# Vision-tower kernel with a routed feed-forward: expert numbers read once, rest weights copied by ScalarE, overlapping channel halves

## The chip, the cores and the metric

One core of a Trainium2 chip runs the whole kernel in one launch. The metric is the device time of that core in microseconds (us), the median over runs. Engine names follow the profile: PE is TensorE, DVE is VectorE, ACT is ScalarE, POOL is GpSimd, SP is SyncE, which only issues DMAs here.

## The reference

The input is 64 images of 64x64x3 and a class token of 192 channels. What is computed:

```python
h = patches(x) @ tok_W + tok_b            # 16x16 patches, 16 tokens per image
h = concat([cls_tok, h], axis=1)          # (64, 17, 192): 1088 tokens
h = h + attention(layernorm(h))           # 12 heads of 16, quantised, log-softmax in integers
xt = layernorm(h)                         # the part that matters here
logits = xt @ Ws + bs                     # 8 experts
route, p = argmax(softmax(logits)), max(softmax(logits))
g = xt @ W1[route] + b1[route]            # 192 -> 768
y = gelu(g) @ W2[route] + b2[route]       # 768 -> 192
out = h + p * y                           # float32
```

## The kernel before, in words

The first part (patches, layer norm, attention, projection, routing) is not touched by the change except for the order of the last few DVE instructions of the routing. The changed stage is the routed feed-forward, the last 110 us.

The routing gives every token a slot in a list sorted by expert. Slots are grouped in units of 64, a unit belongs to one expert, and a step handles two units (128 slots). There are 12 steps (`STEPS`), numbered t = 0 to 11. The expert of every unit stands as an integer in `unit_expert`; `table_ready` says that it is written. Tokens of steps 0 and 1 (`BY_PE`) are gathered by matmuls with one-hot matrices `to_slot[i]` (`fill_slots`); the others go through DRAM (`slots`): POOL scatters rows, SP reads them back in two transfers (`slots_in0`, `slots_in1`).

All weights lie in SBUF. A step needs the weights of two experts chosen at run time, so engines read the expert number from `unit_expert` into a register (`expert_of`, line 307) and address the weights with it. The even unit reads `w1_sb` and `w2_sb` directly by PE; for the odd unit ACT copies the expert's weights into a small buffer (`w1_odd`, `w2_odd`). The 192 input channels are more than the 128 rows of PE: `w1_sb` has channels 0 to 127 for all 768 hidden columns, and `w1_rest` has the 64 channels 128 to 191, hidden half a = 0 in partitions 0 to 63 and half a = 1 in partitions 64 to 127. DVE copies the rest weights of both units into `w1_ends` (`weight_ends`, two copies of 128x384). For the transposed tokens to have the last 64 channels in both partition halves, `normalise` writes them a second time (columns 192 to 255 of `xg_n`).

Per step t the engines do:
- DVE: `normalise(t)` (two instructions, line 1272), `weight_ends(t)` (line 1282), `hidden_bias(t)` (four additions of b1 out of PSUM, line 1293), `finish(t)` (two additions of b2, line 1302, then line 1308, which makes the output row).
- PE: `turn_tokens(t)` (two transposes, L720), `first_product(t)` (8 matmul records with `w1_ends`, L734, then those with `w1_sb` and `w1_odd`, L739 and L741), `turn_hidden(t)` (six transposes, L749), `second_product(t)` (L761, L763).
- ACT: `tokens_out(t)` (L1573), `first_weights(t)` (L1587), `second_weights(t)` (L1593), `gelu(t)` (L1580).
- POOL: `store(t)`, an indirect DMA of the output rows (L449).

The order is written out by hand, engine by engine. In the steady part (t from 3) the loops are

```python
# PE                          # DVE                         # ACT
turn_hidden(t)                weight_ends(t + 1)            gelu(t)
turn_tokens(t + 2)            hidden_bias(t + 1)            tokens_out(t + 2)
first_product(t + 1)          finish(t)                     first_weights(t + 2)
second_product(t)             normalise(t + 3)              second_weights(t + 1)
```

Semaphores tie them: `xg_ready` (normalised tokens, for `turn_tokens`), `w1_ends_ready` and `w1_odd_ready` (for `first_product`), `g_ready` (for `turn_hidden`), `h_ready` (for `second_product`), `g2_psum` (for `finish`). A register is read by a sequencer in program order; the engine named with a q (DVEq, ACTq, PEldq) is that sequencer.

Of the kernel before, what the change touches and what calls it, by code (L numbers as in the profile page):

```python
# [7 lines left out]
ALU = mybir.AluOpType  # L8
# [30 lines left out]
def vit_tower(nc, x, cls_tok, tok_w, tok_b, w_qkv, b_qkv, w_proj, b_proj, ws, bs, w1, b1, w2, b2, out):  # L39
# [31 lines left out]
    with ExitStack() as ctx:  # L71
# [69 lines left out]
        xg_n = [part(area_a, o + 256 * i, [256]) for i in range(2)]  # L141
        o += 2 * 256
# [187 lines left out]
        def _(sp):  # L330
# [128 lines left out]
        def _(pe):  # L459
# [255 lines left out]
            def turn_tokens(t):  # L715
                pe.wait_ge(xg_ready, 2 * t + 2)
                if t >= 1:
                    pe.wait_ge(xgt_ready, t)
                for c in range(2):
                    mm = pe.transpose(ps[:, XT_BANK, c * 128:(c + 1) * 128],  # L720
                                      xg_n[t % 2][:, c * 128:(c + 1) * 128], ident[:, :])
                mm.then_inc(xgt_psum, 1)

            def first_product(t):
                k = t % 2
                even = expert_of(pe, t, 0)
# [4 lines left out]
                for u in range(2):  # L731
                    for a in range(2):
                        rows = slice(a * REST, (a + 1) * REST)
                        pe.matmul(ps[unit(u), 2 * k + a, 0:FH], xg_t[k][rows, 1, unit(u)],  # L734
                                  w1_ends[k][rows, u, :], start=True, stop=False)
                pe.wait_ge(w1_odd_ready, t + 1)
                for a in range(2):
                    half = slice(a * FH, (a + 1) * FH)
                    pe.matmul(ps[unit(0), 2 * k + a, 0:FH], xg_t[k][:, 0, unit(0)], w1_sb[:, even, half],  # L739
                              start=False, stop=True)  # L740
                    pe.matmul(ps[unit(1), 2 * k + a, 0:FH], xg_t[k][:, 0, unit(1)], w1_odd[k][:, half],  # L741
# [11 lines left out]
            def second_product(t):  # L753
                k = t % 2
                even = expert_of(pe, t, 0)
# [14 lines left out]
            pe.wait_ge(w1_in, 48)  # L770
# [24 lines left out]
        def _(v):  # L795
# [469 lines left out]
            v.tensor_scalar(unit_expert[:, :], te_idx[:, :], float(E - 1), None, ALU.min).then_inc(table_ready, 1)  # L1265

            def normalise(t):
# [3 lines left out]
                for to, at in ((slice(0, C), slice(0, C)), (slice(C, 256), slice(128, C))):  # L1271
                    v.tensor_scalar(xg_n[t % 2][:, to], xg[:, t, at], xg[:, t, COL_MEAN:COL_MEAN + 1],
                                    xg[:, t, COL_RSTD:COL_RSTD + 1], ALU.subtract, ALU.mult).then_inc(xg_ready, 1)

            def weight_ends(t):

                k = t % 2
                e = [expert_of(v, t, u) for u in range(2)]
                if t >= 2:
                    v.wait_ge(g1_psum, 2 * (t - 1))  # L1280
                for u in range(2):
                    v.tensor_copy(w1_ends[k][:, u, :], w1_rest[:, e[u], :]).then_inc(w1_ends_ready, 1)  # L1282

            def hidden_bias(t):

                k = t % 2
                e = [expert_of(v, t, u) for u in range(2)]
# [8 lines left out]
            def finish(t):  # L1296

                k = t % 2
                e = [expert_of(v, t, u) for u in range(2)]
# [17 lines left out]
            v.wait_ge(w1_in, 48)  # L1317
# [329 lines left out]
```

## Time and profile before

| | us |
|---|---|
| median of 3 runs | 277.24 |
| lowest and highest | 277.18, 281.9 |
| the profiled execution | 281.55 |
| its span, first to last instruction | 279.5 |
| busy PE, DVE, ACT, POOL | 188.4, 189.9, 132.6, 36.9 |

The profiled execution has 2.05 us outside its span and is 4.31 us longer than the median, close to the highest run. No engine is busy for the whole span, so what matters is which engine waits for which at each turn. The granted clock of PE is 0.781 on average; PE runs at one of two levels, 1.2 and 2.4 GHz.

### The profile page before, as it was taken

Reading aid. Unit: us, or ns where it says so; the run is one execution under the profiler, and the core shown is the slowest. Engines: PE = TensorE matmul, PEld = TensorE weight load, DVE = VectorE, ACT = ScalarE, POOL = GpSimd, SP = SyncE. Lnnn points to the kernel's source line nnn. Section 1 sums busy time; section 2 is a strip of 40 time slices with the busy share of each in tenths; the row PEclk is TensorE's granted clock in tenths of the full one; section 3 lists DMA queues with packets and bytes.
Section 4 is the critical chain, followed back from the end, with each engine's and each line's share of the span. In section 5 each row is a group of like instructions: output and inputs, shape, how many; then the busy total and the mean of one; then the engine's idle time right before and its main releaser. Section 6 shows DMA issues by size and latency. Waiting matters only on the chain.

```text
span 279.5 us, 4516 instructions
## 1 busy us (share of the span) xinstructions
PE 188.4 (67%) x1491; PEld 139.1 (50%) x1491; DVE 189.9 (68%) x488; ACT 132.6 (47%) x174; POOL 36.9 (13%) x60
## 2 busy tenths in 40 slices
PE   3699719699899442679152095869786677866680
PEld 3599714366889331669122084354443344442460
DVE  0297667699699899997798883764644565464541
ACT  1367262955887999931362002562534414244210
POOL 8201021000000000000000337211011110011111
PEclk9999995979655555555555579998979889798997
DMA  6979999000000000000296002410000000000000
GB/s 252 340 237 339 219 328 282 3 0 2 0 1 2 0 0 0 2 0 2 100 361 276 0 17 83 136 41 14 4 13 15 15 0 1 18 14 14 14 3 5
DMA packets 14966, 22.03 MB, mean 79 GB/s; under 512 B 1151, under 2 KB 13120, under 8 KB 14560
## 3 DMA queue, kind: packets, MB, share of 16 engines
q1 hardware_dynamic: 12576, 19.31, 21.8%
q0 software_dynamic: 992, 1.69, 1.9%
q10 hardware_dynamic: 1376, 0.75, 1.1%
q8 instruction: 12, 0.20, 0.3%
q14 instruction: 10, 0.08, 0.1%
HBM read 18.86 MB, written 3.24 MB: 79 GB/s over the span
## 4 chain that ended last, share of the span: by engine, by line
PE 46%; DVE 23%; ACT 15%; issue 6%; DMA 4%; DVEq 3%; POOL 1%; ACTq 0%; POOLq 0%
PE ps L761 9%; PE ps L739 8%; PE ps L561 7%; PE ps L508 5%; DMA area_d<-in_L_tok_W_dram 4%; PE ps L734 4%; PE ps L642 3%; ACT area_d L1492 3%; DVEq L307 3%; PE ps L609 2%; ACT area_c L1412 2%; DVE area_c L321 2%; ACT area_c L1416 2%; DVE area_a L1302 2%; DVE small L934 1%
## 5 line engine op out<-in xcount | busy, mean ns | idle before, releaser
L1293 DVE TENSOR_TENSOR area_a<-ps,area_d 64x384 f32<-64x384 f32 x48 | 26.7, 555 | 22.7 <-PE ps L741 21.4
L761 PE MATMUL ps<-w_sb,area_a 128*64 x144 | 28.1, 348 | 3.1 <-ACT area_a L1580 2.7
L1580 ACT ACTIVATE area_a<-ps 128x768 f32<-128x768 f32 x12 | 9.7, 810 | 42.8 <-PE ps L749 42.6
L763 PE MATMUL ps<-area_c,area_a 128*64 128x192 f32 x144 | 28.1, 348 | 0.0
L561 PE MATMUL ps<-area_c,w_t 96*96 96x512 bf16 (+1 forms) x108 | 22.4, 375 | 8.3 <-DVE area_c L928 8.3
L761 PEld LDWEIGHTS ps<-w_sb,area_a 128*64 128x64 f32 x144 | 21.2, 149 | 11.6 <-issue 8.7
L739 PE MATMUL ps<-w_sb,area_a 128*64 x48 | 23.3, 618 | 0.3 <-ACT area_a L1587 0.3
L449 POOL DMA_INDIRECT out_dram<-area_a x12 | 11.7, 972 | 88.0 <-DVE area_a L1308 88.0
L741 PE MATMUL ps<-area_a 128*64 128x384 f32 x48 | 23.3, 618 | 0.0
L625 PE MATMUL ps<-identb,area_a 96*102 96x96 bf16 x128 | 12.4, 288 | 15.9 <-ACT area_d L1492 13.7
L763 PEld LDWEIGHTS ps<-area_c,area_a 128*64 128x64 f32 x144 | 21.2, 149 | 0.0
L561 PEld LDWEIGHTS ps<-area_c,w_t 96*96 96x96 bf16 x108 | 12.1, 141 | 18.0 <-DVE area_c L928 9.0
L625 PEld LDWEIGHTS ps<-identb,area_a 96*102 96x102 bf16 x128 | 11.5, 203 | 16.8 <-ACT area_d L1492 14.0
L1302 DVE TENSOR_TENSOR area_a<-ps,area_c 64x192 f32<-64x192 f32 x24 | 8.5, 355 | 15.2 <-PE ps L763 14.8
L734 PE MATMUL ps<-area_a 64*64 64x384 f32 x96 | 11.2, 532 | 11.3 <-DVE area_a L1282 7.3
L508 PE MATMUL ps<-area_d,area_a 128*128 128x192 f32 x96 | 17.1, 328 | 1.6 <-DMA area_d<-in_L_tok_W_dram 1.6
L1424 ACT ACTIVATE area_a<-ps,small 96x512 f32<-96x512 f32 (+1 forms) x18 | 10.9, 649 | 11.6 <-PE ps L561 11.6
L508 PEld LDWEIGHTS ps<-area_d,area_a 128*128 128x128 f32 x96 | 15.4, 190 | 1.9 <-issue 1.8
L1587 ACT COPY area_a<-w_sb 128x768 f32 x12 | 10.0, 831 | 11.9 <-DVE unit_expert L1265 9.5
L609 PE MATMUL ps<-area_c,area_a 96*119 96x102 bf16 x128 | 13.5, 304 | 1.8 <-DVE area_c L321 1.7
L1282 DVE COPY area_a<-w_rest 128x384 f32 x24 | 9.2, 426 | 7.4 <-issue 7.4
L609 PEld LDWEIGHTS ps<-area_c,area_a 96*119 96x119 bf16 x128 | 13.0, 219 | 2.2 <-DVE area_c L321 2.2
(240 smaller groups left out, 434.5 us busy)
## 6 DMA issues: line engine op xcount, KB each, us to landing
w_sb<-in_L_ffn_W_dram SPq DMA_DIRECT2D x6, 768.0 KB, 11.5
area_a<-in_x_dram SPq DMA_DIRECT2D x2, 1536.0 KB, 10.3
w_sb<-in_L_ffn_W_dram SPq DMA_DIRECT2D x1, 3072.0 KB, 13.7
area_d<-in_L_ffn_b_dram SPq DMA_DIRECT2D x1, 3072.0 KB, 14.8
w_rest<-in_L_ffn_W_dram SPq DMA_DIRECT2D x2, 768.0 KB, 18.2
slots<-area_c SPq DMA_DIRECT2D x1, 1176.0 KB, 6.7
area_a<-slots SPq DMA_DIRECT2D x1, 784.0 KB, 4.9
area_c<-in_L_ffn_b_dram SPq DMA_DIRECT2D x1, 768.0 KB, 7.8
```

Source lines behind the costliest of these rows:

```text
L449: pool.indirect_dma_start(out=out_rows, out_offset=bass.IndirectOffsetOnAxis(ap=slot_row[:, t:t + 1], axis=0), in_=y_out[k], in_offset=Non ...
L508: mm = pe.matmul(ps[:, 4 + j % 2, 0:C], x_t[j % 2][:, k, :], tokw_sb[:, k, :], start=k == 0, stop=k == KC - 1)
L561: mm = pe.matmul(ps[0:HALF, bank, col:col + b - a], w_t[:, k, c * HALF:(c + 1) * HALF], x_part[0:HALF, q, k, a:b], start=n == 0, stop=n == 5)
L609: mm = pe.matmul(ps[0:R, G // 2, (G % 2) * 2 * M + g * M:(G % 2) * 2 * M + (g + 1) * M], qmask[0:HALF, g, b, :], k_exp[0:HALF, g, b, :, :] ...
L625: mm = pe.transpose(bank_b(5 + n % 3)[0:M, (b - b0) * HALF:(b - b0 + 1) * HALF], v_exp_t[0:HALF, g, b, :, :], identb[0:HALF, 0:HALF])
L734: pe.matmul(ps[unit(u), 2 * k + a, 0:FH], xg_t[k][rows, 1, unit(u)], w1_ends[k][rows, u, :], start=True, stop=False)
L739: pe.matmul(ps[unit(0), 2 * k + a, 0:FH], xg_t[k][:, 0, unit(0)], w1_sb[:, even, half], start=False, stop=True)
L741: pe.matmul(ps[unit(1), 2 * k + a, 0:FH], xg_t[k][:, 0, unit(1)], w1_odd[k][:, half], start=False, stop=True).then_inc(g1_psum, 1)
L761: pe.matmul(ps[unit(0), Y_BANK, 0:C], h_t[k][:, f, unit(0)], w2_sb[:, even, f, :], start=f == 0, stop=f == FC - 1)
L763: mm = pe.matmul(ps[unit(1), Y_BANK, 0:C], h_t[k][:, f, unit(1)], w2_odd[k][:, f, :], start=f == 0, stop=f == FC - 1)
L1293: v.tensor_tensor(g_sb[k][unit(u), a * FH:(a + 1) * FH], ps[unit(u), 2 * k + a, 0:FH], b1_rows[unit(u), e[u], a * FH:(a + 1) * FH], ALU.ad ...
L1302: v.tensor_tensor(y_b[k][unit(u)], ps[unit(u), Y_BANK, 0:C], b2_rows[unit(u), e[u], :], ALU.add).then_inc(y_b_done, 1)
```

## The change

It does four things. (1) `expert_of` is gone: DVE and ACT read both expert numbers of a step with one call (`experts_of`) and keep them in registers until the step's last use; PE reads the even expert once, in `first_product`, and keeps it for `second_product`. DVE's reads for step t+2 stand between `finish(t)` and `normalise(t+3)`. (2) `weight_ends` leaves DVE; ACT makes the two copies in `first_weights`, ahead of the copy into `w1_odd`, one step earlier than DVE did. `first_weights(1)` moves ahead of `tokens_out(1)`. (3) The hidden half a = 0 uses `w1_sb` for channels 0 to 127 and the rest for 128 to 191; half a = 1 uses `w1_sb` for channels 64 to 191 and the rest for 0 to 63. The transposes take the overlapping column ranges 0 to 127 and 64 to 191, and `normalise` is one instruction. The weight load is four DMAs in place of three, with the same bytes. (4) The one-hot matrices of step 1 are made after `unit_expert` in place of before.

```diff
-        def expert_of(engine, t, u):
-            return bass.ds(engine.value_load(unit_expert[0:1, 2 * t + u:2 * t + u + 1], min_val=0, max_val=E - 1), 1)
+        END_ROWS = (slice(REST, 128), slice(0, REST))
+        def experts_of(engine, t):
+            _, values = nc.values_load_multi_w_load_instructions(unit_expert[0:1, 2 * t:2 * t + 2], engines=[engine],
+                                                                 min_val=0, max_val=E - 1)
+            return [bass.ds(e, 1) for e in values]
...
-            sp.dma_start(w1_sb[:, :, :], w1[:, 0:128, :].rearrange("e d f -> d e f")).then_inc(w1_in, 16)
             for a in range(2):
-                sp.dma_start(w1_rest[a * REST:(a + 1) * REST, :, :],
-                             w1[:, 128:C, a * FH:(a + 1) * FH].rearrange("e d f -> d e f")).then_inc(w1_in, 16)
+                half = slice(a * FH, (a + 1) * FH)
+                sp.dma_start(w1_sb[:, :, half], w1[:, a * REST:a * REST + 128, half].rearrange("e d f -> d e f")).then_inc(w1_in, 16)
+                sp.dma_start(w1_rest[END_ROWS[a], :, :],
+                             w1[:, 128 * (1 - a):128 * (1 - a) + REST, half].rearrange("e d f -> d e f")).then_inc(w1_in, 16)
...
             def turn_tokens(t):
-                pe.wait_ge(xg_ready, 2 * t + 2)
+                pe.wait_ge(xg_ready, t + 1)
...
-                                      xg_n[t % 2][:, c * 128:(c + 1) * 128], ident[:, :])
+                                      xg_n[t % 2][:, a * REST:a * REST + 128], ident[:, :])
...
             def first_product(t):
-                even = expert_of(pe, t, 0)
+                even = even_of[t] = bass.ds(pe.value_load(unit_expert[0:1, 2 * t:2 * t + 1], min_val=0, max_val=E - 1), 1)
...
             def second_product(t):
-                even = expert_of(pe, t, 0)
+                even = even_of.pop(t)
...
-            for i in range(BY_PE):
+            def one_hot(i):
                 for j in range(NT):
                     v.tensor_scalar(to_slot[i][:, j, :], slot_idx[:, :], 128.0 * i, n9[1][:, j:j + 1], ALU.add,
                                     ALU.is_equal).then_inc(to_slot_ready, 1)
+            one_hot(0)
...
             v.tensor_scalar(unit_expert[:, :], te_idx[:, :], float(E - 1), None, ALU.min).then_inc(table_ready, 1)
+            one_hot(1)
...
             def normalise(t):
-                for to, at in ((slice(0, C), slice(0, C)), (slice(C, 256), slice(128, C))):
-                    v.tensor_scalar(xg_n[t % 2][:, to], xg[:, t, at], xg[:, t, COL_MEAN:COL_MEAN + 1],
-                                    xg[:, t, COL_RSTD:COL_RSTD + 1], ALU.subtract, ALU.mult).then_inc(xg_ready, 1)
-            def weight_ends(t):
...
-                    v.tensor_copy(w1_ends[k][:, u, :], w1_rest[:, e[u], :]).then_inc(w1_ends_ready, 1)
+                v.tensor_scalar(xg_n[t % 2], xg[:, t, 0:C], xg[:, t, COL_MEAN:COL_MEAN + 1],
+                                xg[:, t, COL_RSTD:COL_RSTD + 1], ALU.subtract, ALU.mult).then_inc(xg_ready, 1)
...
+            for t in range(2):
+                experts[t] = experts_of(mybir.EngineType.DVE, t)
             v.wait_ge(xg0_ready, 1)
             normalise(0)
             v.wait_ge(xg0_ready, 2)
             normalise(1)
-            weight_ends(1)
             slot_rows(0, BY_PE)
             v.wait_ge(b1_in, 16)
             hidden_bias(0)
-            weight_ends(2)
             hidden_bias(1)
-            weight_ends(3)
+            for t in range(2, 4):
+                experts[t] = experts_of(mybir.EngineType.DVE, t)
...
             normalise(5)
+            experts[4] = experts_of(mybir.EngineType.DVE, 4)
             for t in range(3, STEPS):
                 if t + 1 < STEPS:
-                    weight_ends(t + 1)
                     hidden_bias(t + 1)
                 finish(t)
+                if t + 2 < STEPS:
+                    experts[t + 2] = experts_of(mybir.EngineType.DVE, t + 2)
                 if t + 3 < STEPS:
                     normalise(t + 3)
...
             def first_weights(t):
-                odd = expert_of(act, t, 1)
+                k = t % 2
+                experts[t] = experts_of(mybir.EngineType.Activation, t)
                 if t >= 2:
                     act.wait_ge(g1_psum, 2 * (t - 1))
-                act.copy(w1_odd[t % 2], w1_sb[:, odd, :]).then_inc(w1_odd_ready, 1)
+                for u in range(2):
+                    act.copy(w1_ends[k][:, u, :], w1_rest[:, experts[t][u], :]).then_inc(w1_ends_ready, 1)
+                act.copy(w1_odd[k], w1_sb[:, experts[t][1], :]).then_inc(w1_odd_ready, 1)
...
             tokens_out(0)
+            first_weights(1)
             tokens_out(1)
-            first_weights(1)
```

## Rows read from the trace of the kernel before

**Rows 1.** The page's part 2, granted PE clock in 40 slices of the span.
```profile
PEclk9999995979655555555555579998979889798997
```

**Rows 2.** Busy time by stretch: PE, PEld, DVE, ACT, POOL (instructions), clock, DMA share, GB/s.
```profile
204.00:213.70 9.70, 7.20 (x48) 3.88 (x49) 4.69 (x11) 3.31 (x5) 0.97 (x1) 0.82 0.03 10
213.70:221.50 7.80, 5.60 (x51) 3.33 (x51) 4.77 (x11) 2.83 (x5) 0.97 (x1) 1.00 0.04 13
221.50:230.60 9.10, 7.14 (x48) 3.69 (x49) 4.49 (x11) 2.75 (x5) 0.96 (x1) 0.81 0.04 12
```

**Rows 3.** PE's waits from 175 us on: us in total, times, longest.
```profile
PE ps L720 <- DVE area_a L1272: 9.4, 8, 1.2
PE ps L734 <- DVE area_a L1282: 7.3, 7, 1.3
...
PE ps L739 <- ACT area_a L1587: 0.3, 1, 0.3
```

**Rows 4.** The chain of waits through one turn (start us, us, what).
```profile
219.01 0.41 DVE area_a L1308
219.41 0.28 DVE area_a L1272 x2
219.73 0.30 DVEq L307
...
220.47 0.09 DVE area_a L1282
...
220.94 0.45 DVE area_a L1282
...
221.49 1.15 PE ps L734 x8
```

**Rows 5.** The timeline of that turn, of all engines.
```profile
219.34 0.60 DVE L1272 TENSOR_SCALAR area_a<-area_a 128x192 f32<-128x192 f32 x2
220.00 0.44 PE L720 MATMUL ps<-ident,area_a 128*128 128x128 f32 x2 [1.13 <-DVE area_a L1272]
221.11 0.83 ACT L1587 COPY area_a<-w_sb 128x768 f32 x1 [0.27 <-issue]
221.85 1.15 ACT L1593 COPY area_c<-w_sb 128x1152 f32 x1
228.24 0.81 ACT L1580 ACTIVATE area_a<-ps 128x768 f32<-128x768 f32 x1 [5.24 <-PE ps L749]
```

**Rows 6.** Line 307 in the whole span: count, duration in ns least/median/most.
```profile
L307 DVEq TENSOR_LOAD <-unit_expert x72: 297/301/555, 168.9 to 270.5; - x72
L307 DVEq FUSED_REGOPS  x72: 190/190/206, 169.5 to 270.9; - x72
L307 PEldq TENSOR_LOAD <-unit_expert x24: 297/307/495, 171.9 to 268.9; - x24
L307 PEldq FUSED_REGOPS  x24: 151/151/165, 172.5 to 269.3; - x24
```

**Rows 7.** The chain of waits at the start of the stage.
```profile
163.81 3.75 DVE area_a L1258 x18
...
168.44 0.44 DVE unit_expert L1265
168.90 0.56 DVEq L307
...
171.77 0.44 PE ps L720 x2
172.21 1.87 PE ps L708 x10
...
174.75 0.88 PE ps L734 x8
```

**Rows 8.** The chain at step 1, and at the last first product.
```profile
186.94 0.41 issue
...
262.27 2.34 issue
```

More of the change, by code:

```diff
@@ L140, in vit_tower @@
         o = STEPS * PAYW
-        xg_n = [part(area_a, o + 256 * i, [256]) for i in range(2)]
-        o += 2 * 256
+        xg_n = [part(area_a, o + C * i, [C]) for i in range(2)]
+        o += 2 * C
         xg_t = [part(area_a, o + 256 * i, [2, 128]) for i in range(2)]
@@ L715, in turn_tokens @@
             def turn_tokens(t):
-                pe.wait_ge(xg_ready, 2 * t + 2)
+                pe.wait_ge(xg_ready, t + 1)
                 if t >= 1:
                     pe.wait_ge(xgt_ready, t)
-                for c in range(2):
-                    mm = pe.transpose(ps[:, XT_BANK, c * 128:(c + 1) * 128],
-                                      xg_n[t % 2][:, c * 128:(c + 1) * 128], ident[:, :])
+                for a in range(2):
+                    mm = pe.transpose(ps[:, XT_BANK, a * 128:(a + 1) * 128],
+                                      xg_n[t % 2][:, a * REST:a * REST + 128], ident[:, :])
                 mm.then_inc(xgt_psum, 1)
+            even_of = {}
             def first_product(t):
                 k = t % 2
-                even = expert_of(pe, t, 0)
+                even = even_of[t] = bass.ds(pe.value_load(unit_expert[0:1, 2 * t:2 * t + 1], min_val=0, max_val=E - 1), 1)
                 pe.wait_ge(xgt_ready, t + 1)
@@ L732, in first_product @@
                     for a in range(2):
-                        rows = slice(a * REST, (a + 1) * REST)
-                        pe.matmul(ps[unit(u), 2 * k + a, 0:FH], xg_t[k][rows, 1, unit(u)],
-                                  w1_ends[k][rows, u, :], start=True, stop=False)
+                        pe.matmul(ps[unit(u), 2 * k + a, 0:FH], xg_t[k][END_ROWS[a], 1 - a, unit(u)],
+                                  w1_ends[k][END_ROWS[a], u, :], start=True, stop=False)
                 pe.wait_ge(w1_odd_ready, t + 1)
@@ L738, in first_product @@
                     half = slice(a * FH, (a + 1) * FH)
-                    pe.matmul(ps[unit(0), 2 * k + a, 0:FH], xg_t[k][:, 0, unit(0)], w1_sb[:, even, half],
+                    pe.matmul(ps[unit(0), 2 * k + a, 0:FH], xg_t[k][:, a, unit(0)], w1_sb[:, even, half],
                               start=False, stop=True)
-                    pe.matmul(ps[unit(1), 2 * k + a, 0:FH], xg_t[k][:, 0, unit(1)], w1_odd[k][:, half],
+                    pe.matmul(ps[unit(1), 2 * k + a, 0:FH], xg_t[k][:, a, unit(1)], w1_odd[k][:, half],
                               start=False, stop=True).then_inc(g1_psum, 1)
@@ L769, in _ @@
             pe.wait_ge(table_ready, 1)
-            pe.wait_ge(w1_in, 48)
+            pe.wait_ge(w1_in, 64)
             first_product(0)
@@ L1265, in _ @@
             v.tensor_scalar(unit_expert[:, :], te_idx[:, :], float(E - 1), None, ALU.min).then_inc(table_ready, 1)
+            one_hot(1)
+            experts = {}
             def normalise(t):
@@ L1270, in normalise @@
                     v.wait_ge(xgt_psum, t - 1)
-                for to, at in ((slice(0, C), slice(0, C)), (slice(C, 256), slice(128, C))):
-                    v.tensor_scalar(xg_n[t % 2][:, to], xg[:, t, at], xg[:, t, COL_MEAN:COL_MEAN + 1],
-                                    xg[:, t, COL_RSTD:COL_RSTD + 1], ALU.subtract, ALU.mult).then_inc(xg_ready, 1)
-            def weight_ends(t):
[L1277 to L1281, printed above, removed]
-                    v.tensor_copy(w1_ends[k][:, u, :], w1_rest[:, e[u], :]).then_inc(w1_ends_ready, 1)
+                v.tensor_scalar(xg_n[t % 2], xg[:, t, 0:C], xg[:, t, COL_MEAN:COL_MEAN + 1],
+                                xg[:, t, COL_RSTD:COL_RSTD + 1], ALU.subtract, ALU.mult).then_inc(xg_ready, 1)
             def hidden_bias(t):
                 k = t % 2
-                e = [expert_of(v, t, u) for u in range(2)]
+                e = experts[t]
                 if t >= 2:
@@ L1298, in finish @@
                 k = t % 2
-                e = [expert_of(v, t, u) for u in range(2)]
+                e = experts.pop(t)
                 v.wait_ge(g2_psum, t + 1)
@@ L1595, in _ @@
             act.wait_ge(table_ready, 1)
-            act.wait_ge(w1_in, 48)
+            act.wait_ge(w1_in, 64)
             first_weights(0)
```

5 lines of the change are left out of this document (2 added, 3 removed).

## Prediction

> **What bounds the kernel now.** I read the clock row of the page first, then busy time by turn, PE's waits, the chain of waits through one turn, and the timeline of the same turn. In the routed stage each turn (one step of the steady loop) takes 7.8 us when PE is granted 2.4 GHz throughout and 9.1 to 9.7 us when it falls to 1.2 GHz for a part; the two alternate [rows 2]. PE is busy 5.6 us of the 7.8, no other engine more than 4.8. So PE carries the turn, and what it lacks is the time it waits. It waits twice: 8 times for `normalise` ahead of `turn_tokens` (9.4 us), and 7 times for DVE's copies of the rest weights ahead of `first_product` (7.3 us) [rows 3].
>
> The chain shows what stands in that gap [rows 4]. `finish` ends in L1308 at 219.01, two `normalise` instructions follow, DVE's sequencer reads expert numbers, two copies of 128x384 end at 221.39, and PE starts at 221.49. From L1308's start to the first product's start are 2.48 us. In the gap PE has only the 0.44 us of `turn_tokens`. ACT waited 5.24 us before one `gelu` [rows 5], and is nowhere near the end of a turn.
>
> **Part by part.** The sum is made against the profiled execution, 281.55 us, of which 2.05 lie outside the span.
>
> *The price of a read.* A read of one number on DVE is a load of 0.301 and a fused check of 0.190 us [rows 6], with some 0.12 of spaces and an assertion: I take 0.62. Copies could not start in the turn before two of these had passed: the first copy starts at 220.47, and the sequencer reads while the engine still works on what was dispatched earlier [rows 4, 5]. The new call reads two numbers. Nothing in the trace shows what it is made of. It can't be under one read (0.62), and at worst it is two reads (1.24); I take one load, two checks and spaces, 0.85, as it names one range of the table, and keep both ends.
> The Trainium skill, "DMA: Bandwidth & Descriptors", section "Latency and other measured facts", gives a floor of about 600 ns for such a load; by it the call would be some 1.15 us and the six turns below would give only some 0.6 us in all. The 72 loads of this trace have a median of 0.301, so the page's figure isn't used.
>
> *A steady turn.* The copies are gone from DVE, but the read of step t+2 now stands ahead of `normalise(t+3)`, where before no read stood. From L1308's start: 0.05 to dispatch, 0.85 for the read, 0.08 to dispatch, 0.35 for the one `normalise` (two took 0.60 [rows 5]), then `turn_tokens`. PE's own read follows its dispatch: 0.307 + 0.151 [rows 6] and spaces of 0.2, together 0.7, which covers the transposes' 0.44. The first product starts 2.03 us after L1308 in place of 2.48: a gain of 0.4. At 0.62 for the read it is 0.65, at 1.24 it is nothing. Six turns have this form (`normalise` 6 to 11): 2.4 us, from 0 to 3.9. `turn_tokens` itself comes later than now, by about 0.4 us; the copies that it used to wait behind are what pays.
>
> *The turn at t = 3.* `normalise(5)` has no read ahead of it and none of its copies behind: 0.35 + 0.7 and 0.33 to start, 1.4 in place of 2.48, so 1.05.
>
> *The last first product.* PE waits 2.34 us for DVE's copies for step 11, with no `turn_tokens` before it [rows 8]. ACT will have made them a step earlier. What is late next is PE's own read, which runs beside `turn_hidden`: 2.3 us.
>
> *Start of the stage.* The 18 one-hot matrices take 3.75 us [rows 7]; nine of them, 1.9 us, move behind the table, so the table is ready at 167.0 in place of 168.9. ACT then reads (0.85), copies 384, 384 and 768 columns and brings step 0's tokens. A copy of 768 columns takes 0.83 and one of 1152 takes 1.15 [rows 5], so 384 more columns cost 0.32 and a copy of 384 some 0.51. ACT is through with tokens at about 169.9. DVE ends its one-hots at 168.9 and its two reads between 169.6 (run ahead) and 170.6 (not). `turn_tokens(0)` then begins at 170.1 to 171.1 in place of 171.77: I take 1.2 us, 0.7 to 1.6. Behind it the gathering matmuls of step 1 (1.87) and two ACT copies follow unchanged to 174.75 [rows 7]. The one-hots delay nothing: PE works on the earlier ones until 169.2.
>
> *Steps 0 to 2.* `w1_odd(1)` no longer makes PE wait: 0.3 [rows 3]. The narrow `normalise(2)` goes: 0.3. PE's read between `turn_tokens(2)` and `second_product(1)` goes: 0.35 of the 0.41 at 186.94 [rows 8]. In all 0.95.
>
> *ACT.* It gains two copies (1.0) and a longer read (0.25 to 0.6) per turn. It has 5.24 us of waiting before a `gelu` in a slow turn [rows 5] and above 3 in a fast one; if that cover were gone, each turn would lengthen by what is over. At t = 3 `gelu` might come 0.8 us late, with `first_product` (2.3 us) between it and its reader: nothing.
>
> *The loads of weights.* One DMA more on SP's queue and rows half as long, the same bytes, finished in the first third of the span and read at 168 us: nothing. What follows on that queue (w2, the fill, b1, b2) is read just as late.
>
> Sum without the clock: 2.4 + 1.05 + 2.3 + 1.2 + 0.95 = 7.9 us; 4.9 to 9.8 from the ends.
>
> *The clock.* In the stage the clock fell about five times, once at step 1 (the 8 in its row near 190 us [rows 1]) and in every second turn after it; a fall costs 9.1 to 9.7 less 7.8, some 1.5 us [rows 2]. Ahead of the fall at 222 PE had worked 0.44 us of the 2.6 from 218.9 to 221.49 [rows 4, 5]; the new gap is some 2.2 with the same 0.44. That is denser, and several turns as sparse as this one were not followed by a fall, so some should go. I take one or two fewer, 2.2 us, from none (0) to all five (7.5). The Trainium skill ("TensorE: Matmul & The Clock Gate", section on oscillation in real kernels) says that waits between bursts bring the slow clock back at each burst. By that rule the gap left would still cost at each turn, which is rivals A and D; the alternation in rows 2 agrees with it only in every second turn.
>
> The forecast: 281.55 - 7.9 - 2.2 = 271.4 for an execution like the profiled one. The median before is 4.31 lower. I don't know where those 4.31 lie; part may be falls of the clock that the other runs didn't have, of which nothing can then be won. I carry the gain over: 277.24 - 10.1 = 267.1 us.
>
> **Rivals.**
> A. The clock falls as often as before: 277.24 - 7.9 = 269.3. It is the near edge of the forecast and is counted with it.
> B. The stage keeps 2.4 GHz: all five falls go, 277.24 - 7.9 - 7.5 = 261.8. For it: an idle piece of 1.13 and one of 1.05 us become one of about 1.5 and one of 0.3. Against: 1.5 in one piece is more than either.
> C. The new call costs two full reads (1.24) and the steady turns gain nothing: 277.24 - 5.5 = 271.7, or 270 if one fall goes. The wait for the copies is replaced by one for the read. Against: the call names one range.
> D. Slower: the same 1.24 ahead of `normalise` makes PE's first idle piece 1.9 us in each turn, and the clock now falls in every turn, not every second: four more falls, 6 us, against 5.5 gained: 277.7. It decides from the point at which a read passes 1.24, with each 0.1 above it costing 0.6 us more: at 1.5, 279.3. Against: two reads one after the other are the dearest form the trace knows.
> E. The change moves the work but ACT isn't free when needed: `first_weights` stands ahead of `tokens_out(3)` and, in the steady loop, of `second_weights`, which stands ahead of `gelu`. If `gelu` delays `second_product` by 0.3 us in six or seven turns, 2 us of the gain return: 269.
>
> **Chances.** Forecast with A 0.50 (own range 264.5 to 270); B 0.18; C 0.17; D 0.04; E 0.11. This kernel's measurement can tell about 2%, 5.5 us: faster means below 271.7. The forecast, B and E are, and half of C, less a little for unknown terms: 0.84 faster, 0.13 within 2%, 0.03 slower. The range reaches from B's 261.8 to C with the low start gain, 272.5, rounded outward at the low end to 261.5; it leaves out D and the far ends.
>
> **What would show it.** In the profile after: no DVE line copying from `w1_rest`, and PE's 7 waits ahead of L734 for DVE gone. The first product starts 1.9 to 2.2 us after the last instruction of `finish` (2.45 in C). DVE has 12 loads if the call is one load, 24 if it is two. PE's wait for `normalise` is longer than 1.13 per turn. The table is ready 1.9 us earlier relative to the first one-hot, the first product of step 0 about 1.2. No wait of 2.3 before the last first product. Fast turns take about 7.4 us, fewer of them above 9. `gelu`'s waits for PE stay above 1 us. I am wrong if fast turns still take 7.8 (C), if slow turns come each time (D), or if PE waits for ACT ahead of `second_product` or L734 (E).

## The result, and the profile after

| | before | after |
|---|---|---|
| median of 10 runs, us | 280.94 | 272.11 |
| lowest and highest | 277.18, 281.97 | 269.77, 273.9 |
| the profiled execution | 281.55 | 274.25 |
| its span | 279.5 | 272.5 |

The ratio after to before is 0.9735, with a 95% interval of 0.9667 to 0.9804: 2.65% faster, about 7.4 us. That the kernel is faster is shown; that it is so by a full 2% isn't quite, as the interval ends at 0.9804. The ratio leaves out executions that lie 1.5% or more above the fastest of their kernel, so it isn't the quotient of the two medians. The forecast was 3.7%: the direction was right and the size too large. What came is nearest to rival C, in which the new read costs two reads and the steady turns gain nothing; it had 0.17. The read did not cost quite that much (1.10 us in place of 1.24), and the steady turns kept 0.56 us of the 2.4 forecast.

The clock row of the page after answers to [rows 1].

```profile
PEclk9999975968955555555555557999997979799797
```

The busy time of three turns of the loop, from one first product to the next (PE, PEld, DVE, ACT, POOL, clock, DMA share, GB/s), answers to [rows 2].

```profile
207.90:216.90 9.00, 6.92 (x48) 3.56 (x49) 3.73 (x8) 3.99 (x7) 0.97 (x1) 0.84 0.03 11
216.90:226.20 9.30, 7.15 (x48) 3.84 (x49) 3.73 (x8) 3.91 (x7) 0.97 (x1) 0.82 0.04 12
226.20:233.80 7.60, 5.58 (x48) 3.27 (x48) 3.73 (x8) 3.86 (x7) 0.97 (x1) 1.00 0.00 0
```

DVE is busy 3.73 us a turn, not 4.5 to 4.8, ACT 3.9 to 4.0, not 2.8 to 3.3: the copies moved as the diff says. A turn at full clock went only from 7.8 to 7.6, and slow turns, at a clock of 0.82 to 0.84, are still there. They don't alternate strictly: of the seven turns from first product 4 to 11 four are slow (the second, third, fifth and seventh), and the first two rows above are two of them in a row. Before, four of the seven were slow too (the first, third, fifth and seventh).

The chain of waits through one turn after (start us, us, what) answers to [rows 4]. L1309 ends `finish`, L309 is the read of the two numbers, L1282 is `normalise`, L725 `turn_tokens`, L740 the first product.

```profile
223.86 0.42 DVE area_a L1309
224.44 0.19 DVEq L309
224.72 0.19 DVEq L309
225.02 0.39 DVE area_a L1282
225.46 0.44 PE ps L725 x2
225.90 0.31 issue
226.21 0.88 PE ps L740 x8
```

The copies are gone from the chain, and `normalise` starts 1.16 us after the start of L1309 (225.02 less 223.86), where it stood 0.33 after it. From L1309 to the first product are 2.35 us in place of 2.48. What the read is made of shows in the rows of its line over the whole span (count, duration in ns least/median/most), which answer to [rows 6].

```profile
L309 DVEq FUSED_REGOPS  x24: 183/190/206, 168.7 to 258.8; - x24
...
L309 DVEq TENSOR_LOAD <-unit_expert x12: 524/530/778, 167.9 to 257.9; - x12
```

It is one load for both numbers, but of 0.530 us, not 0.301, and then two checks of 0.190 in series. With spaces this is 1.1 us: against two single reads the call saves about 0.1.

PE's waits after, from 170 us on, answer to [rows 3], which are from 175 us on.

```profile
PE ps L725 <- DVE area_a L1282: 13.1, 9, 1.8
PE ps L740 <- ACT area_a L1575: 2.1, 4, 0.7
PE ps L740 <- issue: 1.8, 6, 0.3
```

The 7.3 us ahead of the first product are gone. From 175 us on, the stretch of [rows 3], the wait for `normalise` grew from 9.4 to 12.5 (8 waits both times; the ninth above is that of step 0), and six times PE's own read of the even expert (the "issue" of up to 0.31) now ends last. In the six steady turns alone PE waited 7.0 us for `normalise` and 6.3 for the copies; now it waits 10.6 for `normalise` and 1.9 behind the transposes. So the wait did not go away; most of it moved to the instruction ahead.

At the start of the stage the chain after, for [rows 7], is this (L1264 the one-hots, L1273 the table, L1593 and L1594 ACT's copies, L1607 ACT bringing tokens).

```profile
165.05 1.75 DVE area_a L1264 x9
...
167.69 0.22 DVE unit_expert L1273
167.93 0.70 ACTq L309
...
169.68 0.51 ACT area_a L1593
170.19 0.73 ACT area_a L1594
170.92 0.23 ACT area_a L1607
171.17 0.39 DVE area_a L1282
171.60 0.44 PE ps L725 x2
...
174.59 0.88 PE ps L740 x8
```

And where PE waited 2.34 us at the last first product [rows 8], it goes on at once:

```profile
256.89 0.81 PE ps L755 x6
257.70 0.81 PE ps L740 x8
```

Laid side by side by the starts of the first products, the two profiled executions differ as follows.

| stretch | before | after | gained | forecast |
|---|---|---|---|---|
| routing's last DVE step to first product 0 | 11.12 | 9.72 | 1.40 | 1.2 |
| first product 0 to second product 1 | 12.60 | 11.71 | 0.89 | 0.95 |
| second product 1 (clock fell before, not after) | 3.62 | 2.03 | 1.6 | clock |
| first product 2 to 4 | 13.02 | 11.96 | 1.06 | 1.05 |
| first product 4 to 10, six turns | 51.57 | 50.67 | 0.90 | 2.4 + clock |
| first product 10 to 11 | 9.05 | 6.67 | 2.38 | 2.3 |
| from there to the end | 14.89 | 14.87 | 0.0 | 0 |

In all 8.2 us. Of the falls of the clock three lie in the six turns and one between first products 10 and 11, before and after alike; only the one at step 1 is missing after. The first part of the span, which the change leaves alone but for the weight DMAs, took 1.2 us more in this one execution (the routing's last step begins at 164.87, not 163.63), which leaves the 7.0 us between the spans.

### The profile page after: what moved, and what is told of

It is laid out like the page before. It is cut to its first block, busy times and chain, and to the rows that moved or that the text cites. A ratio compares the mean times of both kernels' runs of the same rounds, so it can differ in the third digit from the quotient of the medians.

```text
span 272.5 us, 4302 instructions
## 1 busy us (share of the span) xinstructions
PE 189.8 (70%) x1491; PEld 140.5 (52%) x1491; DVE 178.2 (65%) x452; ACT 142.3 (52%) x198; POOL 36.8 (14%) x60
## 4 chain that ended last, share of the span: by engine, by line
PE 48%; DVE 22%; ACT 15%; issue 6%; DMA 4%; DVEq 2%; POOL 2%; ACTq 1%; POOLq 0%
PE ps L767 9%; PE ps L745 8%; PE ps L566 7%; PE ps L513 5%; PE ps L740 4%; DMA area_d<-in_L_tok_W_dram 4%; PE ps L647 4%; ACT area_d L1494 3%; PE ps L614 2%; ACT area_c L1414 2%; DVE area_c L325 2%; PE ps L725 2%; ACT area_c L1418 2%; DVE area_a L1303 2%; DVE small L940 1%
## 5 line engine op out<-in xcount | busy, mean ns | idle before, releaser
L767 PE MATMUL ps<-w_sb,area_a 128*64 x144 | 26.7, 337 | 2.8 <-ACT area_a L1582 1.8
L566 PE MATMUL ps<-area_c,w_t 96*96 96x512 bf16 (+1 forms) x108 | 23.5, 388 | 6.7 <-DVE area_c L934 6.7
L769 PE MATMUL ps<-area_c,area_a 128*64 128x192 f32 x144 | 26.7, 337 | 0.0
L767 PEld LDWEIGHTS ps<-w_sb,area_a 128*64 128x64 f32 x144 | 20.4, 144 | 10.5 <-issue 7.9
L1582 ACT ACTIVATE area_a<-ps 128x768 f32<-128x768 f32 x12 | 9.7, 812 | 26.2 <-PE ps L755 26.2
L745 PE MATMUL ps<-w_sb,area_a 128*64 x48 | 22.7, 604 | 0.0
L769 PEld LDWEIGHTS ps<-area_c,area_a 128*64 128x64 f32 x144 | 20.4, 144 | 0.0
L513 PE MATMUL ps<-area_d,area_a 128*128 128x192 f32 x96 | 18.2, 342 | 1.4 <-DMA area_d<-in_L_tok_W_dram 1.4
L1593 ACT COPY area_a<-w_rest 128x384 f32 x24 | 11.1, 509 | 13.9 <-issue 13.9
L513 PEld LDWEIGHTS ps<-area_d,area_a 128*128 128x128 f32 x96 | 16.5, 201 | 1.8 <-DVE area_a L823 1.6
L725 PE MATMUL ps<-ident,area_a 128*128 128x128 f32 x24 | 5.3, 302 | 13.1 <-DVE area_a L1282 13.1
L940 DVE TENSOR_REDUCE small<-area_a 96x1 f32<-96x512 f32 (+2 forms) x18 | 11.6, 646 | 3.8 <-ACT area_a L1426 3.3
## 6 DMA issues: line engine op xcount, KB each, us to landing
w_sb<-in_L_ffn_W_dram SPq DMA_DIRECT2D x2, 1536.0 KB, 12.5
```

What stands on the lines that cost most here:

```text
L513: mm = pe.matmul(ps[:, 4 + j % 2, 0:C], x_t[j % 2][:, k, :], tokw_sb[:, k, :], start=k == 0, stop=k == KC - 1)
L566: mm = pe.matmul(ps[0:HALF, bank, col:col + b - a], w_t[:, k, c * HALF:(c + 1) * HALF], x_part[0:HALF, q, k, a:b], start=n == 0, stop=n == 5)
L745: pe.matmul(ps[unit(0), 2 * k + a, 0:FH], xg_t[k][:, a, unit(0)], w1_sb[:, even, half], start=False, stop=True)
L767: pe.matmul(ps[unit(0), Y_BANK, 0:C], h_t[k][:, f, unit(0)], w2_sb[:, even, f, :], start=f == 0, stop=f == FC - 1)
L769: mm = pe.matmul(ps[unit(1), Y_BANK, 0:C], h_t[k][:, f, unit(1)], w2_odd[k][:, f, :], start=f == 0, stop=f == FC - 1)
L940: mark(v.tensor_reduce(stat[p, 0, 1 + i:1 + i + n], values, AX.X, ALU.max))
```

## The experiments

All but one start from the changed kernel; each was timed in three rounds beside the kernel before, on the same chip. Comparisons with the changed kernel are of medians from different rounds (experiments 9 and 10 also ran on another chip than 1 to 8), and the intervals of experiments 3, 5 and 6 overlap with its own; what their 3 to 4 us are made of is read from the profiles. "The gap" below is the time from the start of the last instruction of `finish` to the start of the next first product in the steady loop.

**1. DVE's read behind `normalise`.**

```diff
-                if t + 2 < STEPS:
-                    experts[t + 2] = experts_of(mybir.EngineType.DVE, t + 2)
                 if t + 3 < STEPS:
                     normalise(t + 3)
+                if t + 2 < STEPS:
+                    experts[t + 2] = experts_of(mybir.EngineType.DVE, t + 2)
```

> The changed kernel with DVE's double read for step t+2 moved behind normalise(t+3). Theory (the read ahead of normalise ate the steady turns' gain): from L1309 to PE's next first product 1.45 us in place of 2.35, PE's wait for normalise 0.8 in place of 1.75, six turns, so 5 us less than the changed kernel, near 265 to 268 us, and ratio to the kernel before near 0.955; with less idle time the clock may fall less often and give 1 to 3 us more. Rival (the turn is held by ScalarE, or by PE's own read): the gap stays within 0.2 us of 2.35 and the time within 1 us of the changed kernel's.

Measured: 261.41 us, ratio 0.9337 (0.9267 to 0.9406), 10.7 us less than the changed kernel. One turn in the chain of waits:

```profile
217.84 0.42 DVE area_a L1309
218.25 0.17 DVEq L309
218.43 0.13 DVE area_a L1282
218.56 0.04 issue
218.60 0.44 PE ps L725 x2
219.04 0.32 issue
219.35 0.83 PE ps L740 x5
```

and the busy time of one turn of the same kernel:

```profile
205.80:212.60 6.80, 5.58 (x52) 3.28 (x53) 3.64 (x8) 3.89 (x7) 0.97 (x2) 1.00 0.04 14
```

The read (L309) now runs beside `normalise`, whose last part is the 0.13. The gap is 1.51 us (1.67 once), turns take 6.8, and the clock does not fall at all in the loop. The read alone cost 0.84 us in each of six turns, 5 us, and the rest of the 10.7 came back with the clock: more than the 1 to 3 us that I expected. In the profiles first products 4 to 11 take 46.2 us in place of 57.3; 5.0 us of that are the gaps, and 6.1 the four falls that are gone. ScalarE, with 3.9 us of work in a turn of 6.8, holds nothing up.

**2. Two single reads in place of the double one.**

```diff
-            _, values = nc.values_load_multi_w_load_instructions(unit_expert[0:1, 2 * t:2 * t + 2], engines=[engine], ...)
-            return [bass.ds(e, 1) for e in values]
+            eng = nc.engines[engine]
+            return [bass.ds(eng.value_load(unit_expert[0:1, 2 * t + u:2 * t + u + 1], min_val=0, max_val=E - 1), 1)
+                    for u in range(2)]
```

> The changed kernel with two single reads at the same places in place of one double read, on DVE and ScalarE. A double read was seen as one load of 0.53 and two checks of 0.19 us, a single one as a load of 0.30 and a check. Theory: two singles take 1.24 against 1.10, so each of six turns is 0.1 to 0.2 us longer, 1 us in all: ratio 0.975 to 0.98. Rival (one double read is what the change lives on, as its words say): at least 3 us slower than the changed kernel.

Measured: 271.82 us, ratio 0.9721 (0.9648 to 0.9793), not told apart from the changed kernel. The gap is 2.46 in place of 2.35, as the chain shows:

```profile
213.99 0.34 DVE area_a L1309
...
214.35 0.19 DVEq L310
...
214.64 0.30 DVEq L310
...
214.97 0.19 DVEq L310
...
215.27 0.39 DVE area_a L1282
```

Reading two numbers in one call is worth 0.11 us a turn, 0.7 us in all, and with the runs' spread that can't be seen in the time.

**3. The rest weights copied by DVE again.**

```diff
+            def weight_ends(t):
+                k = t % 2
+                if t >= 2:
+                    v.wait_ge(g1_psum, 2 * (t - 1))
+                for u in range(2):
+                    v.tensor_copy(w1_ends[k][:, u, :], w1_rest[:, experts[t][u], :]).then_inc(w1_ends_ready, 1)
...
                 if t + 1 < STEPS:
+                    weight_ends(t + 1)
                     hidden_bias(t + 1)
...
-                for u in range(2):
-                    act.copy(w1_ends[k][:, u, :], w1_rest[:, experts[t][u], :]).then_inc(w1_ends_ready, 1)
```

> The changed kernel with the rest weights copied by DVE again, at the places of the kernel before, from the registers already read. Theory: in the six steady turns PE's own read and transposes cover the 0.7 us of the copies nearly whole, so from L1309 to the first product 2.4 to 2.5 in place of 2.35, under 1 us in all; the last first product waits for DVE again, 2 to 2.9 us; the start is 0.4 to 0.7 later. In all 3 to 4 us slower than the changed kernel: ratio 0.985 to 0.99. Rival (moving the copies is what pays in each turn): 0.7 us more in each of eight turns and the start, 7 us slower, no faster than the kernel before.

Measured: 275.81 us, ratio 0.9857 (0.9779 to 0.9936), 3.7 us more than the changed kernel. PE's waits in this kernel:

```profile
PE ps L725 <- DVE area_a L1282: 13.8, 9, 2.1
PE ps L740 <- DVE area_a L1291: 2.4, 6, 0.8
PE ps L740 <- issue: 2.2, 1, 2.2
```

In the steady turns the gap is 2.34 to 2.36 with the copies on DVE, just as without: they run while PE turns tokens and reads its own number. What they cost is the last first product, 2.3 us later (the 2.2 of "issue"), 0.5 us between first products 2 and 4, where no read stands ahead of `normalise`, and 0.3 at the start: 3.1 in all. Against that this profile has three falls of the clock, not four, so the 3.7 us of the medians are not placed to the last. In the steady turns the part of the change that looks largest pays nothing: the copies and PE's way behind `normalise` are of the same length. Whether DVE's copies would stay free with the read out of the way as in experiment 1 was not run.

**4. Matmuls that do nothing, in the wait.**

```diff
                 turn_hidden(t)
                 if t + 2 < STEPS:
+                    for _ in range(20):
+                        pe.matmul(ps[:, 2 * (t % 2), 384:512], ones_b[:, :], ones_b[:, :], start=True, stop=True)
                     turn_tokens(t + 2)
```

> The changed kernel with 20 extra matmuls of 128x128x128 in bf16 behind turn_hidden in the steady loop, written to unused columns of an idle PSUM bank, while PE waits for normalise. They add some 1.1 us of PE work at 2.4 GHz into a wait of 1.75, and change no result. Theory (what PE leaves idle there brings the clock down, and a fall costs 1.5 us): no fall in the steady loop, all turns 7.6 us, four falls fewer, 6 us less than the changed kernel: 265 to 267 us, ratio near 0.955. Rival (the clock falls for another reason, or the falls cost nothing since PE waits anyway): slow turns of 9.0 to 9.5 stay, or the time is within 1 us of the changed kernel's.

Measured: 266.38 us, ratio 0.9515 (0.9443 to 0.9586), 5.7 us less. The timeline of PE in one gap and the busy time of two turns:

```profile
211.40 1.28 PE L796 MATMUL ps<-ones_b 128*128 128x128 bf16 x20
213.30 0.44 PE L725 MATMUL ps<-ident,area_a 128*128 128x128 f32 x2 [0.62 <-DVE area_a L1284]
```

```profile
198.70:206.40 7.70, 6.70 (x68) 4.48 (x69) 3.73 (x8) 3.95 (x7) 1.67 (x2) 1.00 0.03 12
206.40:214.10 7.70, 6.74 (x72) 4.51 (x73) 3.72 (x8) 3.92 (x7) 0.97 (x1) 1.00 0.05 15
```

The gap stays at 2.35 to 2.40, and all turns take 7.6 to 7.7: with 1.28 us of work in a wait that was 1.75, the clock stays up. By the medians the four falls cost 5.7 us, 1.4 each; by the two profiles 1.6 each (first products 4 to 11 take 51.0 us in place of 57.3).

**5. The second `normalise` and the old halves.**

```diff
-                v.tensor_scalar(xg_n[t % 2], xg[:, t, 0:C], ...)
+                for to, at in ((slice(0, C), slice(0, C)), (slice(C, 256), slice(128, C))):
+                    v.tensor_scalar(xg_n[t % 2][:, to], xg[:, t, at], ...)
...
-                sp.dma_start(w1_sb[:, :, half], w1[:, a * REST:a * REST + 128, half]...)
+            sp.dma_start(w1_sb[:, :, :], w1[:, 0:128, :]...)
```

> The changed kernel with the halves as before: channels 128 to 191 written a second time by a second normalise instruction, three weight DMAs. Theory: the second instruction costs 0.28 us in each of the turns where PE waits for normalise (eight), 2 to 2.5 us, and one or two more falls of the clock at 1.5: ratio 0.98 to 0.985. If the half as long rows of the weight DMAs had cost something, the first matmul of the projection and the routing would now come 1 us earlier than in the changed kernel. Rival (the first part of the span, 1.2 us later in the changed kernel's profile, is the price of those DMAs): ratio stays at 0.9735 or below.

Measured: 274.96 us, ratio 0.9863 (0.9779 to 0.9947), 2.9 us more. The gap is 2.56 to 2.62, so 0.23 a turn, and slow turns take up to 9.7. Here the routing's last step begins at 163.19, 1.7 us earlier than in the changed kernel; that alone would speak against the DMAs. But the other profiles with the new DMAs have it at 163.31 to 164.51, and the two others with the old ones at 163.63 and 164.31: the two kinds overlap, and the 1.2 us of the first part are not shown to come from the change.

**6. All one-hots ahead of the table.**

```diff
             one_hot(0)
+            one_hot(1)
...
             v.tensor_scalar(unit_expert[:, :], te_idx[:, :], float(E - 1), None, ALU.min).then_inc(table_ready, 1)
-            one_hot(1)
```

> The changed kernel with both sets of one-hot matrices made before the table, as in the kernel before. Theory: from dest to the first product of step 0 10.9 us in place of 9.7, 1.2 to 1.4 us slower than the changed kernel: ratio 0.977 to 0.979. Rival (the gathering matmuls of step 1 set that start, not the table): within 0.3 us.

Measured: 275.62 us, ratio 0.9869 (0.9768 to 0.997), 3.5 us more. From the routing's last step to the first product 0 are 12.19 us; the changed kernel has 9.72 and the kernel before 11.12. The order is worth 2.5 us here, twice what I expected of it, since without it the reads and ACT's copies would have made the start 1.1 us later than before. Its chain:

```profile
163.69 3.75 DVE area_a L1264 x18
...
168.79 0.87 ACTq L309
...
171.94 0.23 ACT area_a L1607
```

The remaining 1 us of the 3.5 is within the spread of the runs.

**7. PE's read moved too.** DVE's read stands as in experiment 1; `first_product` takes the number that `read_even` has read.

```diff
                 turn_hidden(t)
+                if t + 1 < STEPS:
+                    read_even(t + 1)
                 if t + 2 < STEPS:
                     turn_tokens(t + 2)
```

> The kernel with the read behind normalise, and PE's own read of the even expert moved from behind turn_tokens to behind turn_hidden. Theory: the 0.31 us between the transposes' end and the first product go in six turns, from L1309 to the first product 1.2 in place of 1.51, turns of 6.5 us, 1.8 us less than the 261.4 of the run with only DVE's read moved: 259.5 us, ratio 0.925 to 0.93. Rival (the additions of b1 or ScalarE set the turn by then): turns stay at 6.8.

Measured: 259.66 us, ratio 0.9303 (0.9225 to 0.9382). The gap is 1.13, turns take 6.42 and the clock never falls in the loop. `h_ready` and the additions of b1 don't set the turn yet.

**8. The matmuls of experiment 4 in the kernel before**, at the same place, with nothing else changed.

> The kernel before, with the 20 extra matmuls behind turn_hidden in its steady loop. Theory: no fall of the clock in the steady loop, all its turns 7.8 to 7.9 us, four falls of 1.5 us fewer; the one at step 1 stays. 5 to 6 us less than before: ratio 0.98. It says what the clock takes from the kernel before, with no read or copy moved. Rival (falls cost only in the changed kernel, or the filler delays turn_tokens by as much): ratio 0.99 to 1.0.

Measured: 274.89 us, ratio 0.985 (0.9759 to 0.9942). Busy time of turns:

```profile
203.05:211.08 8.03, 6.70 (x69) 4.46 (x69) 4.69 (x11) 3.32 (x5) 0.97 (x1) 1.00 0.04 12
211.08:218.84 7.76, 6.70 (x68) 4.44 (x69) 4.77 (x11) 2.80 (x5) 0.97 (x1) 1.00 0.05 15
```

All turns of the loop are at full clock, where four of seven were slow before. From first product 0 to 11 the profiled execution takes 81.6 us in place of 89.9. That is not the loop alone. The turns from first product 4 to 11 give 6.6, 1.65 for each of four falls. Another 1.5 come from step 1 (first product 1 to 2, 11.55 in place of 13.07): the clock stayed at 1.00 there, though the code up to the loop is that of the kernel before, so that fall can stay away without the change. And at the last first product, 257.05, where no extra matmuls stand ahead, the clock falls in this profile and not in that of before: from there to the end are 16.45 us in place of 14.89.

The changed kernel with the extra matmuls (266.38) is 8.5 us better than the kernel before with them (274.89), and its span is 8.9 us shorter (264.6, 273.5). The two profiles place all of the 8.9: 1.0 in the first part (the routing's last step begins at 163.31 and at 164.31), 1.6 for that fall at the last first product, and 6.3 for the terms of the change without the clock, by the stretches of the table above 1.40, 0.96, 0.95, 0.65 and 2.33. The profiles of before and after come to the same 6.3 (1.40 + 0.89 + 1.06 + 0.56 + 2.38). So that is what the change itself is worth with the clock left aside, where the prediction had 7.9.

**9. One of the two reads ahead of `normalise`.**

```diff
                 if t + 2 < STEPS:
-                    experts[t + 2] = experts_of(mybir.EngineType.DVE, t + 2)
+                    experts[t + 2] = [single(v, t + 2, 0)]
                 if t + 3 < STEPS:
                     normalise(t + 3)
+                if t + 2 < STEPS:
+                    experts[t + 2].append(single(v, t + 2, 1))
```

> The changed kernel with the double read split: one single read of DVE ahead of normalise(t+3), the other behind it. It sets the price that stands ahead of normalise to the low end of the forecast, 0.62 us. Theory (the price of the read is the only term that was off): from L1309 to the first product 1.85 to 1.95 us, turns of 7.15 to 7.25, 0.45 less than the changed kernel in each of six turns; the idle time lies between that of the changed kernel (four falls) and of the run with no read ahead (none), so zero to three falls: 263.5 to 269. Rival (any read ahead costs its full 1.1, since the sequencer must first drain): 2.35 as in the changed kernel.

Measured: 268.07 us, ratio 0.9526 (0.9471 to 0.958). The busy time of turns:

```profile
199.70:206.80 7.10, 5.58 (x48) 3.26 (x48) 3.73 (x8) 3.86 (x7) 1.27 (x2) 1.00 0.04 13
206.80:215.60 8.80, 7.15 (x48) 3.63 (x49) 3.73 (x8) 3.91 (x7) 0.99 (x2) 0.81 0.03 11
215.60:222.80 7.20, 5.62 (x52) 3.35 (x53) 3.73 (x8) 3.97 (x7) 1.04 (x2) 1.00 0.05 15
```

The gap is 1.85 in five of the six turns (2.38 once, where an `issue` of 0.40 follows the read) and a turn at full clock 7.14, as expected from the price, and there are two slow turns, not four. None, one and two reads ahead give gaps of 1.51, 1.85 and 2.46 (2.35 as one call), and the clock falls in the loop go from none to two to four. The first read costs only 0.34, since its beginning runs while L1309 still works; the second costs its whole 0.6.

**10. The start of the stage as well.**

The rest is as in experiment 7.

```diff
+            v.wait_ge(xg0_ready, 1)
+            normalise(0)
             v.wait_ge(table_ready, 1)
             for t in range(2):
                 experts[t] = experts_of(mybir.EngineType.DVE, t)
-            v.wait_ge(xg0_ready, 1)
-            normalise(0)
...
-            act.wait_ge(table_ready, 1)
-            act.wait_ge(w1_in, 64)
-            first_weights(0)
             for t in range(BY_PE):
                 act.wait_ge(xg0_psum, t + 1)
                 act.copy(xg[:, t, :], ps[:, 2 + t, 0:PAYW]).then_inc(xg0_ready, 1)
+                if t == 0:
+                    act.wait_ge(table_ready, 1)
+                    act.wait_ge(w1_in, 64)
+                    first_weights(0)
```

> The kernel with both reads moved, and at the start of the stage ScalarE brings step 0's tokens before it reads the table and copies weights, and DVE normalises step 0 before its reads. Theory: DVE no longer waits 1.2 us for ScalarE there, from dest to the first product of step 0 8.5 in place of 9.7 us, the rest as in the run with both reads moved: 258.4 us, ratio near 0.926. Rival (the last gathering matmuls, not step 0's tokens, set that start): within 0.3 us of 259.7.

Measured: 258.04 us, ratio 0.9182 (0.9142 to 0.9222). The chain at the start is now PE alone:

```profile
165.41 5.16 PE ps L713 x26
170.56 0.22 PE ps L725 x2
170.78 1.87 PE ps L713 x10
```

From the routing's last step to the first product 0 are 9.10 us, 0.6 less than in the changed kernel; I expected 1.2, but the gathering matmuls of step 1 end only at 170.56 and now come last. It is the fastest kernel of the study, 23 us under the kernel before.

## Why the prediction was wrong in size

**The step that failed** is "The price of a read", and through it "A steady turn". I took 0.85 us for the double read, on the ground that the call names one range of the table; it is 1.1, near my upper end of 1.24. The gain of a turn is 0.1 in place of 0.4 us: the six gaps were 2.18 to 2.74 before, 14.83 us together, and are 2.34 to 2.50 after, 14.27 together, so 0.56 us in place of 2.4. The order of waits was as told: the read is ahead of `normalise`, the copies no longer end last, and `turn_tokens` begins later than before. One sentence on it was wrong: the copies "are what pays" in a steady turn. Experiment 3 has them on DVE with the gap unchanged at 2.34 to 2.36; what a steady turn could gain hung on the price of the read alone. Experiments 1, 2 and 9 set the read's cost ahead of `normalise` to nothing, to two single reads and to one; the gap followed each time. By my sum the gap is 2.03 with a read of 0.85, so 1.80 with 0.62 and 2.42 with 1.24; experiment 9 measured 1.85 and experiment 2 measured 2.46. With 1.10 it gives 2.28, and 2.35 was measured. So the sum was right but for this one price. The 1.15 us that the prediction worked out and set aside came nearer, but by chance: a single load is 0.301, as it says there, and only the second number makes it 0.530.

The price I took had the check per number and the load per call. The trace before had no load of two numbers, but it had the check as an instruction of its own for every number, 72 and 72 [rows 6], so two checks were sure, and I did count them. The load I took at the price of one. The Trainium skill, "Runtime: NRT & Kernel Launch", section "Instruction fetch mechanics", states of the loads from HBM ahead of a kernel that they cost some 200 ns per register even in bulk. The two rows here, 0.301 for one number and 0.530 for two, so 0.229 for the second, agree with it, for loads from SBUF.

**The other terms** held: the start 1.40 for 1.2, steps 0 to 2 0.89 for 0.95, the turn at t = 3 1.06 for 1.05 (its gap alone went from 2.47 to 1.52, 0.95; the other 0.1 is the end of the fall at step 1), the last first product 2.38 for 2.3. At the start I had ACT through with step 0's tokens 6.3 us after the routing's last step (169.9 less 163.63), and it was 6.3 (170.92 and 0.23, 171.15, less 164.87); `normalise` waited for just that, and DVE's two reads were hidden. That the two agree is luck: the table was ready after 3.0 us where I had 3.4 (167.91 less 164.87, 167.0 less 163.63), and ACT then took 3.2 where I had 2.9. Three sums in the prediction are a little off and change nothing: 2.48 less 1.4 is 1.08, not 1.05; the low ends add up to 5.0, not 4.9; and C with the low start gain is 272.2, not 272.5.

**The clock.** I took one or two falls fewer of five, 2.2 us; the profile has one fewer, 1.6 us. The count came out, and that was luck. I had argued from the denser gap of the loop, and the loop has four falls before and four after. The missing one is that at step 1, and the profile of experiment 8 lacks it too, with the code of the kernel before up to there; that its absence comes from the change is not shown. A fall costs 1.4 us by the medians of experiment 4 and 1.6 by its profile; the rows of before gave 1.5. The Trainium skill ("TensorE: Matmul & The Clock Gate", section on oscillation in real kernels) has waits between bursts that bring the slow clock back. Experiments 4 and 8, where only the idle time was filled and the falls in the loop went, agree with that; but its case is a wait for a DMA that is longer than the burst, with a slow burst each time, and here PE waits 1.75 of 7.6 us and four turns of seven are slow. Why these turns and not the others isn't settled here.

**The base.** The three runs that I was shown had their median at 277.24; ten runs have it at 280.94. I carried the gain over to the lower one. C's 271.7 stands near the measured 272.11 only because of that shift; against the profiled execution C with one fall less is 281.55 - 5.5 - 1.5 = 274.6, and 274.25 was measured. Set against the profiled execution, my 271.4 missed the measured 274.25 by 2.9: 1.8 from the steady turns' read, 0.6 from the clock and 1.2 from the first part of the span, less 0.8 that went better: 0.2 in the other terms, 0.3 outside the span, 0.3 left over in the six turns. The 3.7 us between the two medians were never explained, and still aren't. The starts of the routing's last step in twelve profiles spread over 1.7 us in all. Falls of the clock may be another part: in the round of experiments 5 to 8 the kernel before ran 277.1 and 277.7 us with a mean clock of 0.785 and 0.784, and 281.7 and 281.8 with 0.771 and 0.772, and the fall at step 1 is in one profile of that code and not in the other. That this is the cause isn't shown, as the profiled execution has 0.781 at 281.55.

**Rivals.** A, the clock falls as before: true of the loop, with four falls both times, and not of step 1. B, no falls: not for this change, but for experiments 1, 7 and 10. C, a read of 1.24 and no gain in the steady turns: nearly, with 1.10, 0.56 us, fast turns of 7.6 in place of 7.8, and one load of two numbers (12 loads), not two loads. D, slower: its mechanism, a read of 1.24 ahead of `normalise`, was run as experiment 2, and the clock fell four times, not in every turn: 0.972. E, ScalarE in the way: no; `gelu` waits for PE 11 times in the changed kernel, 26.2 us in all, and PE waits for `gelu` twice, 1.8 us, where before it did so three times, 2.7 us.

## What to carry to other kernels

Ask of each instruction that is moved what now stands ahead of the work that another engine waits for: a read into a register is not counted as busy, yet 1.1 us of it sat on the chain in each turn. When a unit of copies is taken off an engine, look at the next path beside it (here PE's own read and transposes): it may be of the same length, and then the copies were free. And when PE waits in a loop, price the wait twice, once as time and once through the clock: 5 us less waiting brought 10.7.

## What the runs showed that I had not expected

- A load of two numbers into registers takes 0.530 us on DVE where one takes 0.301, and each number has its own check of 0.190: a double read is 1.1 us, two single reads 1.24.
- Twenty matmuls that compute nothing made the changed kernel 5.7 us faster and the kernel before 1.5% faster, with the gap unchanged.
- With the same code up to the loop one profile has a fall of the clock at step 1 and another has none, which is 1.5 us.
- With the gap at 1.51 in place of 2.35 us, the granted clock stayed at 2.4 GHz through the loop; at 1.85 it fell twice, at 2.35 and at 2.46 four times.
- Two copies of 128x384 took 0.93 us on ACT and 0.62 on DVE, and yet the kernel was faster with them on ACT, as ACT had the time.
